# One of seven PSUM banks moves from the ring of the scores to the ring of the maxima

## Chip, cores and metric

The kernel runs on one core of a Trainium2 chip. The metric is the time of one launch on the device in microseconds (us), as a median over runs. A core has the engines TensorE (PE in the profile; its weight loads are PEld), VectorE (DVE), ScalarE (ACT), GpSimd (POOL) and SyncE (SP), which run their own instruction streams side by side and wait for each other by semaphores, and DMA queues. TensorE writes its products to PSUM, which here is used as eight banks of 512 f32 values for each of 128 partitions.

## What is computed

One transformer block on x of 2 x 1024 x 512 (f32): layer norm, attention with 32 heads of 16 and ALiBi bias, causal, with layer norm of q and k ahead of the heads, an output projection, a residual, then a layer norm and a feed-forward product with a weight that is summed from four signed binary bases.

```
x = x + attn(layernorm(x))
x = x + layernorm(x) @ W_q.T,   W_q = sum_k alphas[k] * bases[k]

attn:  q, k, v = split(clip(h @ Wqkv.T, -8, 8))
       q, k    = layer_norm(q), layer_norm(k)          # over all 512 columns, with weight and bias
       scores  = q k^T / 4 + slope[head] * (key - query), masked to key <= query
       out     = (softmax(scores) v) @ Wout.T
```

## The kernel before

The work has three stages. First come the projections of 16 tiles of 128 rows each (to about 166 us). Then come 16 **groups**, each of four heads of one of the two batch entries, over all 1024 positions (to about 636 us). The output stage closes. All engines' streams are written out by hand; nothing is scheduled by a compiler. `exp_step(s)` is what each engine does at step s; one step belongs to one **entry**.

A group's scores are cut into 12 units, pairs of a half of the queries (`h`) and a block of 128 keys (`kb`). A unit has 512, 384, 256 or 128 query columns and four heads; a score bank of 512 columns holds one head of the wide units or two heads of the narrow ones, so that a group has `NE` = 40 **entries**, numbered here 0 to 39: units 0 and 1 are entries 0 to 7, units 2 and 3 are entries 8 to 11 (two heads each), units 4 to 9 are entries 12 to 35, units 10 and 11 are entries 36 to 39. Even entries hold even heads, which lie on the lower 64 rows of the PE array, odd ones lie on the upper 64 rows.

For each entry PE forms the transposed scores as the sum of a product of `first_k` and `first_q` and one or two products of `second_k` and `second_q` (line 1068), ACT takes the exponential into `probs` (line 752, called exp here), POOL masks the diagonal blocks (line 649), and eight f32 matmuls per unit weigh V with `probs` (line 1103, `weigh`; the program has four, the profile shows eight). `weigh` of a unit comes `PV_AFTER` = 6 entries after the unit's last entry. The bias and minus the row maximum are rows of `first` and `second`.

The maximum of each row must be known before the group's scores are formed. Therefore PE also forms the scores the other way around, queries on partitions, in 38 **pieces** a group (line 1049, with two mask products of line 1045 ahead of a diagonal piece), and DVE takes their maxima (line 922) into `stats`. Pieces of group n+1 run beside entries of group n, `EARLY` = 14 entries ahead: at entry 26 of group n the pieces of group n+2 begin. There is at most one piece at an entry, always in the other half of the array. Once the 38 pieces are reduced, DVE joins them (line 892), PE turns the result (line 1117) ahead of entry 28, ACT copies it twice with a minus sign (lines 735 and 736), POOL forms the low part (line 629), and SP sends four DMAs of the shift rows into `second_q` (line 484), for which entry 0 of the next group waits.

PSUM in this stage: bank 7 collects the weighed V. The other seven are two rings. The **MAX ring** holds pieces; its bank may be written again once DVE has reduced the piece `MAX_RING` before. The **EXP ring** holds entries and, in a place of its own ahead of entry 28, the turned maxima; its bank may be written again when the occupant `EXP_RING` places before has been read by ACT (`ring_free`, line 346; `entry_place` gives the place, `turn_place` that of the turned maxima).

PE's order in a step is: if s is at `TURN_AT` = 28, the transposition; then `score(s, False)`, the entry's first product, which waits for the EXP ring; then the piece, if there is one, `score_max`, which waits for the MAX ring; then `score(s, True)`, the rest of the entry; then, after entries 1, 3, 5, 9, 13, 15, 17, 21, 25, 29, 33 and 37, `weigh`. An engine works through its stream in order, so that a wait of one of these holds up all that stand behind it.

At the seam of the stages the first eight pieces of group 0 run on PE ahead of the transposes of tile 15. `qk_clipped` counts the tiles whose q and k have left their banks (1 and 2 for even tiles, 3 and 4 for odd ones).

Of the kernel before, what the change touches and what calls it, by code (L numbers as in the profile page):

```python
# [20 lines left out]
TILES = BATCH * SEQ // P  # L21
# [61 lines left out]
NE = len(ENTRIES)  # L83
assert all(ENTRIES[k][1][0] % PAIR == k % PAIR for k in range(NE))
UNIT_END = [max(k for k in range(NE) if ENTRIES[k][0] == u) for u in range(NU)]
EXP_RING = 4
EARLY = 14
TURN_AT = NE - EARLY + 2
CYCLE = NE + 1
# [9 lines left out]
def entry_place(s):  # L99

    n, k = s // NE, s % NE
    return 1 + CYCLE * n + k + (k >= TURN_AT)


def turn_place(n):

    return 1 + CYCLE * (n - 1) + TURN_AT if n else 0
# [17 lines left out]

PIECES = max_pieces()
NM = len(PIECES)
MAX_RING = 3
STATS = 3


# [39 lines left out]
def build(nc, x, wqkv_t, qk_w, qk_b, wout_t, bases_t, alphas, bias_rows, step_rows, masks, out):  # L171
# [7 lines left out]
    def sem(name):  # L179
        return ctx.enter_context(nc.semaphore(name))  # L180
# [8 lines left out]
    with ctx:  # L189
# [81 lines left out]

        ps = ctx.enter_context(nc.psum_tensor("ps", [P, 8, BANK], F32))
        XT_BANK, QK_BANK, V_BANK, QKT_BANK = 0, (1, 3), 5, 6
        EXP_BANK, PV_BANK, MAX_BANK = 3, 7, 0
        O_BANK, YT_BANK, FF_BANK = (0, 1), (2, 3), (4, 5)


# [18 lines left out]
        qk_clipped, v_clipped = sem("qk_clipped"), sem("v_clipped")  # L296
# [49 lines left out]
        def ring_free(eng, place):  # L346

            place -= EXP_RING
            if place < 0:
# [324 lines left out]
        def _(act):  # L674
# [51 lines left out]
            def exp_step(s):  # L726
# [5 lines left out]
                if s % NE == TURN_AT % NE and 0 <= n < GROUPS:  # L732
                    act.wait_ge(max_turned, n + 1)
                    turned = ps[0:G * TPB, EXP_BANK + turn_place(n) % EXP_RING, 0:P]
                    act.activation(shift[n % 2][:], turned, ACT.Copy, scale=-1.0).then_inc(shift_hi_ready, 1)
                    act.activation(shift_hi[n % 2][:], turned, ACT.Copy, scale=-1.0).then_inc(shift_hi_ready, 1)  # L736

                if 0 <= s < GROUPS * NE:
# [6 lines left out]
                    if len(heads) == 1:  # L745
                        weights = probs[w % P_SLOTS][:, heads[0], 0:cols]
                        scores = ps[:, EXP_BANK + entry_place(s) % EXP_RING, 0:cols]
                    else:
                        weights = probs[w % P_SLOTS][:].rearrange("p (a e) t -> p e a t", a=PAIR)[:, heads[0], :, 0:cols]
                        scores = ps[:, EXP_BANK + entry_place(s) % EXP_RING, 0:PAIR * cols].rearrange(  # L750
                            "p (a t) -> p a t", a=PAIR)
# [55 lines left out]
        def _(dve):  # L807
# [96 lines left out]
            def take_max(n, m, half):  # L904

                segments, cols, z, diagonal = PIECES[m]
                bank = MAX_BANK + (NTAKE * n + TAKE_PLACE[m, half]) % MAX_RING
                scores = ps[:, bank, 0:len(segments) * cols]
# [70 lines left out]
        def _(pe):  # L979
# [51 lines left out]
            def score_max(n, m, half):  # L1031

                segments, cols, _, diagonal = PIECES[m]
                at = NTAKE * n + TAKE_PLACE[m, half]
                bank = MAX_BANK + at % MAX_RING
                if TAKE_PLACE[m, half] == 0:
                    pe.wait_ge(stack_loaded[n % STACKS], 16 * (4 + STACK_LOADS * (n // STACKS + 1)))
                if at < MAX_RING:
                    pe.wait_ge(qk_clipped, TILES - 1)
                else:  # L1040
                    pe.wait_ge(max_taken, at - MAX_RING + 1)
                if diagonal:
                    mine = slice(half * HALF_ROWS, (half + 1) * HALF_ROWS)
                    for h in range(2):
                        pe.matmul(ps[:, bank, :].rearrange("p (r h t) -> p r h t", r=G, h=2)[:, :, h, :],  # L1045
                                  late_q[h][mine, :], one_hot[mine, :, :], start=(h == 0), stop=False)
                rows = slice(half * HALF_ROWS, half * HALF_ROWS + FIRST_K)
                for r, (hp, i, key) in enumerate(segments):
                    last = pe.matmul(ps[:, bank, r * cols:(r + 1) * cols],  # L1049
                                     first_q[n % STACKS][rows, hp, i * P:(i + 1) * P],  # L1050
                                     first_k[n % STACKS][rows, hp, key:key + cols],
                                     start=not diagonal, stop=not diagonal or r == len(segments) - 1)
                last.then_inc(max_scored, 1)

            def score(s, second):
# [4 lines left out]
                kb = UNITS[u][1]  # L1060
                bank = EXP_BANK + entry_place(s) % EXP_RING
                if s % NE == 0:
# [46 lines left out]
            def exp_step(s):  # L1109
                n = (s + NE - TURN_AT) // NE  # L1110
                if s % NE == TURN_AT % NE and 0 <= n < GROUPS:
                    if n == 0:
                        pe.wait_ge(rest_ready, TILES)
                        pe.wait_ge(v_clipped, TILES)
                    ring_free(pe, turn_place(n))
                    pe.wait_ge(max_joined, n + 1)
                    pe.transpose(ps[0:G * TPB, EXP_BANK + turn_place(n) % EXP_RING, 0:P],
                                 peak[n % 2][:], ident[:]).then_inc(max_turned, 1)

                if 0 <= s < GROUPS * NE:  # L1120
                    score(s, False)

                v, n = (s + EARLY) % NE, (s + EARLY) // NE + 1
                if 0 <= n < GROUPS:
                    for m, half in PLAN[v]:
                        score_max(n, m, half)

                if 0 <= s < GROUPS * NE:
                    score(s, True)

                e = s - PV_AFTER
                if 0 <= e < GROUPS * NE:
                    u = ENTRIES[e % NE][0]
                    if e % NE == UNIT_END[u]:
                        weigh(e // NE * NU + u)
# [107 lines left out]
```

## Time and profile before

| | us |
|---|---|
| median of 3 runs | 751.24 (749.94 to 752.16) |
| profiled execution, its own time | 752.16 |
| its span, first to last instruction | 750.4 |
| PE, DVE, ACT, POOL busy | 684.3, 573.3, 414.2, 312.3 |
| entry 0 of group 0 starts on PE | 224.46 |
| entry 0 of group 5, of group 6, of group 15 starts | 356.84, 381.81, 613.47 |

The span is the time from the first to the last instruction of the program; the launch takes about 1.8 us more. "Busy" is the union of an engine's instructions. Matmuls are pipelined and overlap, in the two halves of the array above all, so that a busy PE is not one at its peak. A row of a timeline reads: start, length, engine, line, operation, output<-inputs, shapes, how many were merged in the row, and in brackets the idle time of the engine before it and what ended it.

### The profile page before, as it was taken

How to read it: one execution, taken by the hardware profiler on the slowest of the kernel's cores; microseconds unless marked ns; L12 is line 12 of the kernel's file. 1: busy time of each engine (PE TensorE's matmuls, PEld its weight loads, DVE VectorE, ACT ScalarE, POOL GpSimd, SP SyncE). 2: the span in 40 equal slices, each digit the busy share in tenths (PEclk: the TensorE clock that was granted, in tenths of full speed). 3: DMA queues.
4: the chain of work that ended last, by engine and by line, in shares of the span. 5: the costliest groups of instructions: out<-in, count | busy, mean ns of one | idle time of the engine just before them, and what ended most of it. 6: DMA issues, size and time to landing. Idle time of an engine off the chain costs nothing.

```text
span 750.4 us, 16038 instructions
## 1 busy us (share of the span) xinstructions
PE 684.3 (91%) x6096; PEld 410.7 (55%) x6096; DVE 573.3 (76%) x990; ACT 414.2 (55%) x855; POOL 312.3 (42%) x403
## 2 busy tenths in 40 slices
PE   3999999993929799999999999999999999399998
PEld 3888888871305344544444444444445442378886
DVE  6798899974929699999899979899899830176654
ACT  4133332231007788888788868788788888222221
POOL 1477677773111362542642633113222323544440
PEclk9999999995558899999999999999999999699999
DMA  8225555564676234334433442343434201444441
GB/s 286 85 76 160 154 158 169 154 182 136 190 200 184 96 104 127 106 97 118 126 96 100 119 129 74 108 132 86 122 102 120 73 23 37 124 138 138 136 150 72
DMA packets 102828, 93.64 MB, mean 125 GB/s; under 512 B 12408, under 2 KB 82680, under 8 KB 102752
## 3 DMA queue, kind: packets, MB, share of 16 engines
q1 hardware_dynamic: 100640, 90.52, 41.8%
q0 software_dynamic: 2112, 2.10, 1.2%
q8 instruction: 49, 0.80, 0.5%
q14 instruction: 27, 0.22, 0.1%
HBM read 57.44 MB, written 33.82 MB: 122 GB/s over the span
## 4 chain that ended last, share of the span: by engine, by line
PE 61%; SPq 16%; DMA 8%; DVE 6%; issue 5%; POOL 2%; ACT 2%; DVEq 0%; POOLq 0%; ACTq 0%
PE ps L1068 19%; PE ps L1103 18%; SPq L400 9%; PE ps L1049 7%; PE ps L983 5%; PE ps L985 4%; PE ps L984 4%; SPq L433 4%; DMA second_q<-shift_lo 2%; DMA x_in<-in_x 2%; PE ps L1045 2%; SPq L484 1%; PE ps L991 1%; DVE qk_stat L867 1%; DMA wout_raw<-in_wout_t 1%
## 5 line engine op out<-in xcount | busy, mean ns | idle before, releaser
L922 DVE TENSOR_REDUCE stats<-ps 128x1 f32<-128x512 f32 (+3 forms) x608 | 362.1, 656 | 68.2 <-PE ps L1049 65.0
L752 ACT ACTIVATE probs<-ps 128x512 f32<-128x512 f32 (+2 forms) x640 | 312.8, 558 | 94.4 <-PE ps L1068 88.9
L1049 PE MATMUL ps<-first_k,first_q 54*128 54x128 bf16 (+3 forms) x1152 | 225.7, 285 | 13.8 <-issue 10.9
L1068 PE MATMUL ps<-first_q,first_k 54*128 54x512 bf16 (+3 forms) x768 | 197.2, 332 | 22.5 <-DMA second_q<-shift_lo 18.1
L1068 PE MATMUL ps<-second_q,second_k 64*128 64x128 bf16 (+4 forms) x1152 | 203.2, 276 | 0.0
L1103 PE MATMUL ps<-probs,v_sb 128*32 128x512 f32 (+3 forms) x1536 | 165.0, 502 | 1.6 <-issue 0.7
L649 POOL TENSOR_SCALAR_AFFINE_SELECT probs<-probs 128x256 f32<-128x256 f32 x256 | 102.4, 406 | 143.0 <-ACT probs L752 137.6
L1068 PEld LDWEIGHTS ps<-first_q,first_k 54*128 54x128 bf16 x768 | 56.7, 95 | 149.1 <-ACT probs L752 118.9
L1049 PEld LDWEIGHTS ps<-first_k,first_q 54*128 54x128 bf16 x1152 | 93.9, 96 | 53.8 <-DVE stats L922 26.5
L1068 PEld LDWEIGHTS ps<-second_q,second_k 50*128 50x128 bf16 (+1 forms) x1152 | 92.8, 96 | 21.8 <-issue 2.6
L983 PE MATMUL ps<-wqkv_hi,xt_hi 128*128 128x512 f32 x192 | 77.3, 403 | 0.0
L985 PE MATMUL ps<-wqkv_hi,xt_lo 128*128 128x512 f32 x192 | 75.7, 394 | 0.0
L984 PE MATMUL ps<-wqkv_lo,xt_hi 128*128 128x512 f32 x192 | 75.6, 394 | 0.0
L589 POOL TENSOR_TENSOR qk<-qk,qk_gain 128x1024 f32<-128x1024 f32 x16 | 38.3, 2396 | 58.3 <-DVE qk L884 58.3
L629 POOL TENSOR_TENSOR shift_lo<-shift,shift_hi 32x128 bf16<-32x128 f32 x16 | 6.7, 422 | 126.6 <-ACT shift_hi L736 126.6
L944 DVE TENSOR_TENSOR x<-ps,x 128x512 f32<-128x512 f32 x16 | 11.0, 687 | 58.2 <-PE ps L985 58.2
L1045 PE MATMUL ps<-mask_sb 64*128 64x256 bf16 x256 | 51.0, 280 | 0.0
L1103 PEld LDWEIGHTS ps<-probs,v_sb 128*32 128x32 f32 x1536 | 30.6, 108 | 35.4 <-ACT probs L752 13.8
L581 POOL TENSOR_TENSOR parts<-rest,parts 128x1024 bf16<-128x1024 f32 x16 | 36.1, 2257 | 14.4 <-ACT parts L717 14.4
L985 PEld LDWEIGHTS ps<-wqkv_hi,xt_lo 128*128 128x128 f32 x192 | 36.6, 190 | 8.0
L984 PEld LDWEIGHTS ps<-wqkv_lo,xt_hi 128*128 128x128 f32 x192 | 36.7, 191 | 7.2
L983 PEld LDWEIGHTS ps<-wqkv_hi,xt_hi 128*128 128x128 f32 x192 | 36.7, 191 | 7.2
(79 smaller groups left out, 783.7 us busy)
## 6 DMA issues: line engine op xcount, KB each, us to landing
parts_dram<-parts SPq DMA_DIRECT2D x96, 128.0 KB, 2.2
v_dram<-v_ext SPq DMA_DIRECT2D x16, 512.0 KB, 3.4
v_sb<-v_dram SPq DMA_DIRECT2D x16, 512.0 KB, 4.2
o_dram<-o_sb SPq DMA_DIRECT2D x32, 256.0 KB
first_q<-parts_dram SPq DMA_DIRECT2D x96, 64.0 KB
first_k<-parts_dram SPq DMA_DIRECT2D x96, 64.0 KB
second_q<-parts_dram SPq DMA_DIRECT2D x96, 64.0 KB
second_k<-parts_dram SPq DMA_DIRECT2D x96, 64.0 KB
```

What stands on the lines that cost most here:

```text
L400: sp.dma_start(parts_dram[i, n, half, tt // TPB, :, :, ds((tt % TPB) * P, 2 * P)], parts[t // 2 % 2][:, n, i, :, :] .rearrange("p (a e) t ...
L589: pool.tensor_tensor(qk[t % 2][:], qk[t % 2][:], qk_gain[:], ALU.mult).then_inc(qk_scaled, 1)
L649: pool.affine_select(out=turned, in_=turned, compare_op=ALU.is_ge, fill=0.0, base=0, pattern=[[0, 2], [1, P]], channel_multiplier=-1).then ...
L752: act.activation(weights, scores, ACT.Exp, scale=SCALE).then_inc(exp_done, 1)
L922: dve.tensor_reduce(to, scores, AX.X, ALU.max).then_inc(max_taken, 1)
L983: pe.matmul(to, hi[:, c, :], w_hi[:, c, :], start=(c == 0), stop=False)
L984: pe.matmul(to, hi[:, c, :], w_lo[:, c, :], start=False, stop=False)
L985: last = pe.matmul(to, lo[:, c, :], w_hi[:, c, :], start=False, stop=(c == DC - 1))
L1045: pe.matmul(ps[:, bank, :].rearrange("p (r h t) -> p r h t", r=G, h=2)[:, :, h, :], late_q[h][mine, :], one_hot[mine, :, :], start=(h == 0 ...
L1049: last = pe.matmul(ps[:, bank, r * cols:(r + 1) * cols], first_q[n % STACKS][rows, hp, i * P:(i + 1) * P], first_k[n % STACKS][rows, hp, k ...
L1068: return pe.matmul(ps[:, bank, r * cols + first:r * cols + last], stack_k[n % STACKS][rows, heads[r] // PAIR, kb * P:(kb + 1) * P], stack_ ...
L1103: last = pe.matmul(ps[j * VW:(j + 1) * VW, PV_BANK, to:to + cols], v_sb[n % 2][:, kb, j * VW:(j + 1) * VW], probs[w % P_SLOTS][:, j, 0:col ...
```

## The change

`EXP_RING` goes from 4 to 3, `MAX_RING` from 3 to 4. The MAX ring now has banks 0 to 3, the EXP ring 4 to 6. Since bank 3 belonged to q of tile 15, the fourth piece of the program waits for the clip of that tile (16 in place of 15 of `qk_clipped`). Nothing else changes: each engine has the same instructions in the same order.

```diff
-EXP_RING = 4
+EXP_RING = 3
...
-MAX_RING = 3
+MAX_RING = 4
...
-        EXP_BANK, PV_BANK, MAX_BANK = 3, 7, 0
+        EXP_BANK, PV_BANK, MAX_BANK = 4, 7, 0
...
                 if at < MAX_RING:
-                    pe.wait_ge(qk_clipped, TILES - 1)
+                    pe.wait_ge(qk_clipped, TILES - (at < MAX_RING - 1))
                 else:
                     pe.wait_ge(max_taken, at - MAX_RING + 1)
```

What changes are the waits of PE. On PE at the start of group 0's pieces, ahead of tile 15's transposes (line 991):

```order
-L1049 MATMUL ps<-first_k,first_q 128x512 [waits qk_clipped] x2
-L1049 MATMUL ps<-first_k,first_q 128x512 [waits max_taken] x5
+L1049 MATMUL ps<-first_k,first_q 128x512 [waits qk_clipped] x3
+L1049 MATMUL ps<-first_k,first_q 128x512 [waits max_taken] x4
 L991 MATMUL ps<-ident,qk 128x128 [waits rest_ready,qk_ready]
```

Of the eight pieces five waited for a reduction, now four do.

On PE in every group but the last, the stretch from the weighing after entry 29 to entry 31 (`shift_hi_ready` counts ACT's copies of the turned maxima, `exp_done` the exps, `max_taken` the reductions):

```order
 L1103 MATMUL ps<-probs,v_sb 32x512 [waits exp_done]
 L1103 MATMUL ps<-probs,v_sb 32x512 x3
-L1068 MATMUL ps<-first_q,first_k 128x512 [waits exp_done]
-L1049 MATMUL ps<-first_k,first_q 128x512 [waits max_taken]
-L1068 MATMUL ps<-second_q,second_k 128x128
-L1068 MATMUL ps<-second_q,second_k 128x384
 L1068 MATMUL ps<-first_q,first_k 128x512 [waits shift_hi_ready]
+L1049 MATMUL ps<-first_k,first_q 128x512 [waits max_taken]
+L1068 MATMUL ps<-second_q,second_k 128x128
+L1068 MATMUL ps<-second_q,second_k 128x384
+L1068 MATMUL ps<-first_q,first_k 128x512 [waits exp_done]
```

The same instructions stand there; the wait for the place of the turned maxima moves from entry 31 to entry 30, since it is now three places back. At all other entries and pieces the names of the waits stay and only their counts change: one exp later, one reduction earlier.

## Rows read from the trace of the kernel before

**Rows 1.** The page: busy time by engine, and the chain by engine.
```profile
PE 684.3 (91%) x6096; PEld 410.7 (55%) x6096; DVE 573.3 (76%) x990; ACT 414.2 (55%) x855; POOL 312.3 (42%) x403
...
PE 61%; SPq 16%; DMA 8%; DVE 6%; issue 5%; POOL 2%; ACT 2%; DVEq 0%; POOLq 0%; ACTq 0%
```

**Rows 2.** Busy time by stretch; columns in the first row.
```profile
core 0: us, PE busy (x) PEld busy (x) DVE busy (x) ACT busy (x) POOL busy (x), PEclk, DMA share, GB/s
264.00:350.00 86.00, 86.00 (x1054) 42.29 (x1054) 78.62 (x135) 70.13 (x151) 39.68 (x68) 1.00 0.40 114
434.00:438.00 4.00, 3.89 (x27) 1.27 (x27) 1.95 (x3) 1.24 (x3) 0.41 (x1) 0.57 0.51 137
612.00:640.00 28.00, 23.99 (x261) 8.42 (x258) 1.75 (x1) 21.81 (x48) 12.05 (x25) 0.98 0.12 29
```

**Rows 3.** Timeline of PE in group 5: entries 28, 29, 32, 33, 37, 39, next 1.
```profile
374.67 0.39 PE L1068 MATMUL ps<-first_q,first_k 54*128 54x512 bf16 x1
...
375.00 0.39 PE L1068 MATMUL ps<-first_q,first_k 54*128 54x512 bf16 x1
...
377.20 0.32 PE L1068 MATMUL ps<-first_q,first_k 54*128 54x384 bf16 x1
...
377.36 0.33 PE L1068 MATMUL ps<-second_q,second_k 64*128 64x128 bf16 x2
377.42 0.32 PE L1068 MATMUL ps<-first_q,first_k 54*128 54x384 bf16 x1
377.71 0.39 PE L1049 MATMUL ps<-first_k,first_q 54*128 54x512 bf16 x1
...
378.03 1.07 PE L1103 MATMUL ps<-probs,v_sb 128*32 128x512 f32 x8
...
379.76 0.27 PE L1068 MATMUL ps<-first_q,first_k 54*128 54x256 bf16 x1
...
380.02 0.28 PE L1068 MATMUL ps<-second_q,second_k 64*128 64x128 bf16 x2
...
380.47 1.06 PE L1103 MATMUL ps<-probs,v_sb 128*32 128x512 f32 x8
...
382.15 0.37 PE L1068 MATMUL ps<-first_q,first_k 54*128 54x512 bf16 x1
```

**Rows 4.** Timeline of DVE: the reduction that frees entry 33's piece.
```profile
376.96 0.69 DVE L922 TENSOR_REDUCE stats<-ps 128x1 f32<-128x512 f32 x1 [0.35 <-PE ps L1049]
```

**Rows 5.** Timeline of ACT: exps of entries 27, 30, 34 and 38 of group 5.
```profile
374.84 0.59 ACT L752 ACTIVATE probs<-ps 128x512 f32<-128x512 f32 x1
...
377.18 0.60 ACT L752 ACTIVATE probs<-ps 128x512 f32<-128x512 f32 x1 [0.49 <-PE ps L1068]
...
379.56 0.49 ACT L752 ACTIVATE probs<-ps 128x384 f32<-128x384 f32 x1 [0.54 <-PE ps L1068]
...
381.94 0.38 ACT L752 ACTIVATE probs<-ps 128x256 f32<-128x256 f32 x1 [0.53 <-PE ps L1068]
```

**Rows 6.** Waits: engine, line, releaser, us in total, times, longest.
```profile
PEld ps L1049 <- DVE stats L922: 26.5, 62, 2.8
...
PEld ps L1068 <- DMA second_q<-shift_lo: 20.0, 6, 14.7
```

**Rows 7.** Timeline of PE: first product of entry 25 in group 15.
```profile
626.32 0.39 PE L1068 MATMUL ps<-first_q,first_k 54*128 54x512 bf16 x1
```

**Rows 8.** Timeline of ACT: exp of entry 22 in group 15.
```profile
626.49 0.60 ACT L752 ACTIVATE probs<-ps 128x512 f32<-128x512 f32 x1 [0.22 <-PE ps L1068]
```

**Rows 9.** Timeline of PE in group 0: entry 30, and the weighing after 33.
```profile
248.05 0.61 PE L1068 MATMUL ps<-first_q,first_k 54*128 54x512 bf16 x1 [3.75 <-ACT probs L752]
...
250.51 1.93 PE L1103 MATMUL ps<-probs,v_sb 128*32 128x512 f32 x8
```

**Rows 10.** Timeline of ACT: exp of entry 27 in group 0.
```profile
247.41 0.58 ACT L752 ACTIVATE probs<-ps 128x512 f32<-128x512 f32 x1
```

**Rows 11.** Timeline of PE: entry 39 of group 4, entry 0 of group 5.
```profile
355.71 0.22 PE L1068 MATMUL ps<-first_q,first_k 54*128 54x128 bf16 x1
...
356.84 0.39 PE L1068 MATMUL ps<-first_q,first_k 54*128 54x512 bf16 x1 [0.74 <-DMA second_q<-shift_lo]
```

## The prediction

> **What bounds the kernel now.** I read the page's top first, then the table by stretches, then narrow timelines of the attention stage. The page shows TensorE (PE) busy in 91% of the span and holding 61% of the chain that ended last [rows 1]. In a stretch of whole groups (264 to 350 us) PE is busy all of the time at the full granted clock, VectorE (DVE) 78.6 of 86 us, ScalarE (ACT) 70.1 [rows 2]. So PE's own order sets the pace: any moment at which its next instruction is held back moves everything after it. Busy shares cannot show such moments, since matmuls in the two halves of the array overlap and their ends are drawn late; the reader has to compare starts.
>
> I count the 40 score entries of a group from 0. Around each, PE issues: the first product of entry k (it waits for its EXP bank), one piece of the next group's maxima (waits for its MAX bank), the rest of the entry, and after entries 1, 3, 5, 9, 13, 15, 17, 21, 25, 29, 33 and 37 the eight f32 matmuls that weigh V. Before the change the first product waits for the exponential (exp) four places back, the piece for the reduction three pieces back.
>
> Group 5 is my sample; the groups 1 to 13 repeat it to a few hundredths. Entry 33: its first product starts at 377.42, the piece behind it only at 377.71, 0.06 after the end of the reduction that frees its bank (376.96 + 0.69 = 377.65), and the weighing at 378.03 [rows 3, 4]. This is the wait that the change removes. The view of waits gives it 26.5 us in 62 places [rows 6], but on weight loads, which overlap streaming; PE loses less.
>
> **What is removed.** With four MAX banks the piece of entry 33 could start with its first product, at most 0.29 earlier. At entry 37 it is 380.02 - 379.76 = 0.26 [rows 3], at 9 as much as at 33, at 21 and 25 0.04 each: a ceiling of 0.9 us a group.
>
> **What is added.** With three EXP banks entry k waits for the exp three places back. The turned maxima take a place ahead of entry 28, so entries 28 and 29 wait for exps 26 and 27, only two back, and entry 30 for the two copies that follow exp 27 on ACT, over long before it starts. From an exp's end to the product it frees I take 0.06 us, as after the reduction. ACT stood idle for PE ahead of exps 26, 30, 34 and 38 (0.49 and 0.54 us in the rows of 30 and 34 [rows 5]), so these move with PE, and the shifts add up instead of being absorbed. Present start [rows 3] against the end of the exp that is needed then [rows 5] plus 0.06:
> - 29: 375.00 against 374.84 + 0.59 + 0.06 = 375.49. Its unit ends 0.49 later (28's own wait lies inside this).
> - 33: 377.42 against 377.18 + 0.60 + 0.06 = 377.84. Its two products stream 0.16 each (377.36 - 377.20), and the weighing follows 0.1 behind: 378.26 instead of 378.03, 0.23 later. Here the new wait swallows the one removed.
> - 37: 379.76 against 379.56 + 0.49 + 0.06 = 380.11. From its second product (380.02) to the weighing (380.47) it needs 0.45, and 0.11 ahead of that: 380.67, 0.20 later.
> - 1 of the next group: 382.15 against 381.94 + 0.38 + 0.06 = 382.38: 0.23 later.
> - 13, read in the same way: 0.24 later. 9: its exp frees it at 361.81, but its piece now waits for DVE until 361.95: 0.03 earlier. 21 and 25: 0.04 earlier each, all that stays of the gain.
> Sum 0.49 + 0.23 + 0.20 + 0.23 + 0.24 - 0.11 = 1.28 us a group; in groups 1 to 13 16.6 us. Unknown is what a late first product costs the unit's end. Below, it costs only what the piece's start moves: 0.36 + 0.13 + 0.09 + 0.23 + 0.03 - 0.14 = 0.70. Above, it costs the bare wait and nothing is returned: 0.49 + 0.42 + 0.35 + 0.23 + 0.39 + 0.15 = 2.03. I take the value between, since in entries 33 and 37 the entry's own products, not the piece, then end the unit.
>
> **Group 15 has no pieces** beside it, so no gain, and PE already runs into ACT. Entry 25 starts at 626.32; the exp of 22 ends at 626.49 + 0.60, which frees it at 627.15, 0.83 later [rows 7, 8]. Entry 33 reads the same, 0.84. Ten such places of 0.1 to 0.84, less what an output copy that is awaited anyway hides at 9 and 21: 4.0 us (bounds: these two alone, 1.7; ten of this size, 8.3). Group 14 has no pieces from entry 26 on: 29 gives 0.5, 33 0.84, 37 0.4, its front 0.15: 1.9 us.
>
> **Group 0** has a special place. PE scored entry 29 at 242.7 and weighed after it, then stood still until 248.05, because ACT waited for a weight from memory and only then made exp 27 (247.41 + 0.58) [rows 9, 10]. With three banks entry 29 needs exp 27, so its two products (0.43 each at the half clock granted there) and the weighing (1.9 there [rows 9]) fall behind the stall: 2.8 us. Later entries of the group add 0.4, earlier ones are hidden: 3.2 us, bounds 0.5 (half-speed work hides beside ACT's) and 3.5.
>
> **What gives time back.** Seven groups start late because the shift rows, sent after the turned maxima, have not landed: group 5's entry 0 starts 1.13 us after group 4's entry 39 where 0.12 is enough, released by that DMA [rows 11]; the starts in the seven groups read in this way give 0.19, 1.01, 0.11, 1.95, 0.79, 1.57 and 0.43 (groups 3, 5, 7, 8, 10, 12, 14). The view of waits has 20.0 us in 6 places, 14.7 of it ahead of group 0 [rows 6]. The maxima are turned ahead of entry 28's product, so the transfer does not move, while the waits at 29, 33 and 37 put 0.92 us more over it. Covered: 0.19 + 0.92 + 0.11 + 0.92 + 0.79 + 0.92 + 0.43 = 4.3 us, and where some wait stays entry 1 loses nothing: another 0.5.
>
> **Costed at nothing:** the start. The eight early pieces wait once less, so tile 15's transposes come some 0.6 us (a reduction) earlier, but SyncE's queue works through stores and loads until past 207 us whatever they do; the fourth piece's changed wait is for a clip that DVE does before its first reduction anyway. Without that cover it is a gain of 0.6.
>
> Sum: 16.6 + 4.0 + 1.9 + 3.2 - 4.3 - 0.5 = +20.9 us on the profiled execution's 752.16, which is 0.92 above the median of the runs, 751.24. On the median: 772.1.
>
> **Rivals.**
> 1. *The relief of DVE wins* (faster): entries 9, 33 and 37, 0.9 us a group in 14 groups, 12.6, less about 3.9 that late shift rows take back: 742.5. It decides if exps end 0.4 us or more earlier, against the product that needs them, than I read. For it: DVE is busier than ACT [rows 2]. Against it: five entries a group start before the end of the exp they would need. The Trainium skill (Perfetto Trace Analysis, Identifying the Most-Contended Engine) says to optimize the engine with the highest occupancy first; of the two that share these banks that is DVE, and by that rule the bank should pay there. The compared starts speak against it. 5%.
> 2. *The waits only change places*: the unit ends with its piece, 0.70 a group, 9.1 + 4.0 + 1.9 + 3.2 - 4.8: 764.6. 12%.
> 3. *The clock falls.* More short stops in PE's stream might lower it. One fall stands in the stage, 434 to 438 us at a mean of 0.57 [rows 2], 1.7 us of full speed lost; 15 of them: 772.1 + 26 = 798. In group 15 PE already stops this often, at 0.98, so 5%. The Trainium skill (TensorE: Matmul & The Clock Gate, A second HAM failure mode) tells of a kernel whose cycling through PSUM banks idled PE so often that the clock swung between its two levels; the stretches here show none of it yet.
> 4. *The two cancel* and the time stays: the loss would have to be a tenth. 2%.
> 5. *The bare waits count* (2.03 a group): 782. 5%.
>
> **Chances and range.** My forecast has 71%, with bounds of its own of about 766 to 778. The range takes in most of rival 2 and reaches towards 5: 763 to 781. Slower by over 0.3% (about what a measurement of this kernel can tell from no change) 93%, within 2%, faster 5%.
>
> **What the profile after would show.** Pieces hardly wait for DVE any more; first products start 0.06 us behind an exp at entries 1, 13, 29, 33 and 37; from entry 28 to the next entry 1 8.6 us instead of 382.15 - 374.67 = 7.48 [rows 3]; smaller waits for the shift rows; in group 0 entry 29 behind the stall at 248; the granted clock as now. If entries 33 and 37 stay where they were within their unit, rival 1 holds; if the weighing starts only 0.1 later, rival 2; if the clock drops, rival 3.

## The result, and the profile after

| | before | after |
|---|---|---|
| median of the runs, us | 751.55 (4 runs, 749.94 to 752.16) | 771.11 (4 runs, 769.95 to 771.86) |
| profiled execution, its own time / span | 752.16 / 750.4 | 771.41 / 769.7 |
| ratio of the times | | 1.0261, 95% interval 1.0244 to 1.0277 |

The change costs 19.6 us. The forecast was a loss of 20.9 us and a time of 772.1 us, counted from the 751.24 us of the first three runs.

The page of the changed kernel, by engine, and its chain by engine (before in [rows 1]):

```profile
PE 695.8 (90%) x6096; PEld 413.0 (54%) x6096; DVE 574.6 (75%) x990; ACT 415.4 (54%) x855; POOL 313.2 (41%) x403
...
PE 62%; SPq 15%; DMA 6%; DVE 5%; issue 5%; ACT 4%; POOL 2%; DVEq 0%; POOLq 0%; ACTq 0%
```

DVE and ACT do the same work in more time. The one figure of the page that points to the cause is ACT's share of the chain, 4% instead of 2%. The view of waits says more (before in [rows 6]; before had 118.9 us in 162 places for PE's weight loads that wait for exps):

```profile
PEld ps L1068 <- ACT probs L752: 135.3, 225, 6.0
...
PEld ps L1049 <- DVE stats L922: 17.3, 32, 2.8
PEld ps L1068 <- DMA second_q<-shift_lo: 16.8, 2, 16.1
```

Waits for DVE fell from 62 places to 32, waits for exps rose from 162 to 225, and of the six waits for the shift rows two are left, the large one ahead of group 0 among them. The totals hide where the waits for DVE lie. In the kernel before 18.4 of the 26.5 us, in 34 places, stand ahead of 224.4 us, at pieces that PE forms before entry 0 of group 0. In its whole groups, from 260 to 612 us, there is only this:

```profile
PEld ps L1049 <- DVE stats L922: 7.7, 27, 0.3
```

That is two places in a group, of 0.3 us each. In the changed kernel none of the 32 places lies in this stretch; all of its 17.3 us stand ahead of group 0.

Timeline of PE in group 6 of the changed kernel, entries 29, 33 and 37, and entry 1 of group 7 (before in [rows 3]):

```profile
409.89 0.39 PE L1068 MATMUL ps<-first_q,first_k 54*128 54x512 bf16 x1 [0.25 <-ACT probs L752]
...
410.38 0.39 PE L1068 MATMUL ps<-first_q,first_k 54*128 54x512 bf16 x1
410.39 0.39 PE L1049 MATMUL ps<-first_k,first_q 54*128 54x512 bf16 x1
...
410.92 1.06 PE L1103 MATMUL ps<-probs,v_sb 128*32 128x512 f32 x8
...
413.22 0.33 PE L1068 MATMUL ps<-first_q,first_k 54*128 54x384 bf16 x1
413.22 0.39 PE L1049 MATMUL ps<-first_k,first_q 54*128 54x512 bf16 x1
...
413.65 1.06 PE L1103 MATMUL ps<-probs,v_sb 128*32 128x512 f32 x8
...
415.74 0.28 PE L1068 MATMUL ps<-first_q,first_k 54*128 54x256 bf16 x1
...
418.20 0.39 PE L1068 MATMUL ps<-first_q,first_k 54*128 54x512 bf16 x1
```

Timeline of ACT, the exps of entries 27, 30, 34 and 38 there (before in [rows 5]):

```profile
409.74 0.59 ACT L752 ACTIVATE probs<-ps 128x512 f32<-128x512 f32 x1
...
412.57 0.60 ACT L752 ACTIVATE probs<-ps 128x512 f32<-128x512 f32 x1 [0.94 <-PE ps L1068]
...
415.19 0.49 ACT L752 ACTIVATE probs<-ps 128x384 f32<-128x384 f32 x1 [0.77 <-PE ps L1068]
...
417.77 0.38 ACT L752 ACTIVATE probs<-ps 128x256 f32<-128x256 f32 x1 [0.72 <-PE ps L1068]
```

Add start and length of an exp and compare with a product: 409.74 + 0.59 = 410.33, and 29 starts at 410.38; 412.57 + 0.60 = 413.17, and 33 starts at 413.22; in the same way 415.68 and 37 at 415.74, 418.15 and 1 at 418.20. Four first products start 0.05 to 0.06 us behind the exp three entries (at 29 two) back. The piece at 413.22 starts with its first product; before it trailed by 0.29. And ACT, which holds PE up, stands idle for PE just before (0.94 us ahead of exp 30, 0.49 before the change): the two take turns in waiting. That is what a ring that is one bank too short looks like.

Where the 19.3 us between the spans lie, by PE's first products of entry 0 (read from timelines; group 1 at 255.44 and 258.77, group 14 at 588.59 and 602.48, group 15 at 613.47 and 629.70, entry 39 of group 15 at 634.91 and 655.22):

| stretch | before, us | after, us | difference | forecast |
|---|---|---|---|---|
| up to group 0 | 224.46 | 224.60 | +0.1 | 0 |
| group 0 | 30.98 | 34.17 | +3.2 | +3.2 |
| groups 1 to 13 | 333.15 | 343.71 | +10.6 | +12 |
| group 14 | 24.88 | 27.22 | +2.3 | +1.9 |
| group 15 to its last entry | 21.44 | 25.52 | +4.1 | +4.0 |
| the rest of the span | 115.5 | 114.5 | -1.0 | 0 |

(The forecast for the groups 1 to 13 was 16.6, less 4.3 and 0.5.) Groups that wait for no DMA repeat to 0.01 us. Here is the weighing after entry 29 in groups 5 and 6 of the kernel before:

```profile
375.53 1.07 PE L1103 MATMUL ps<-probs,v_sb 128*32 128x512 f32 x8
...
400.61 1.07 PE L1103 MATMUL ps<-probs,v_sb 128*32 128x512 f32 x8
```

And in group 7 of the changed kernel (group 6 has it at 410.92, above):

```profile
437.33 1.07 PE L1103 MATMUL ps<-probs,v_sb 128*32 128x512 f32 x8
```

A group takes 26.41 us instead of 25.08: 1.33 us more, and 1.28 were forecast.

The stage's clock, by stretch (before in [rows 2]):

```profile
264.00:350.00 86.00, 84.61 (x1003) 40.30 (x1002) 74.79 (x128) 67.27 (x144) 41.88 (x72) 1.00 0.37 106
434.00:438.00 4.00, 3.75 (x34) 1.03 (x31) 3.96 (x8) 3.19 (x8) 1.39 (x2) 1.00 0.49 146
```

More short stops did not lower it: from 255.5 to 655 us it is 1.00, the start of group 8 (444.04) included, where the clock fell in the kernel before. In group 0 it is 0.80, and 0.81 before.

### The profile page after: what moved, and what is told of

The parts are those of the page before. It is cut to its first block, busy times and chain, and to the rows that moved or that the text cites. A ratio compares the mean times of both kernels' runs of the same rounds, so it can differ in the third digit from the quotient of the medians.

```text
span 769.7 us, 16038 instructions
## 1 busy us (share of the span) xinstructions
PE 695.8 (90%) x6096; PEld 413.0 (54%) x6096; DVE 574.6 (75%) x990; ACT 415.4 (54%) x855; POOL 313.2 (41%) x403
## 4 chain that ended last, share of the span: by engine, by line
PE 62%; SPq 15%; DMA 6%; DVE 5%; issue 5%; ACT 4%; POOL 2%; DVEq 0%; POOLq 0%; ACTq 0%
PE ps L1068 22%; PE ps L1103 19%; SPq L400 8%; PE ps L1049 6%; PE ps L983 4%; PE ps L985 4%; PE ps L984 4%; SPq L433 4%; ACT probs L752 3%; DMA x_in<-in_x 2%; PE ps L1045 2%; PE ps L991 1%; DVE qk_stat L867 1%; DMA wout_raw<-in_wout_t 1%; DVE qk L863 1%
## 5 line engine op out<-in xcount | busy, mean ns | idle before, releaser
L1068 PE MATMUL ps<-first_q,first_k 54*128 54x512 bf16 (+3 forms) x768 | 211.1, 330 | 30.3 <-DMA second_q<-shift_lo 16.1
L1049 PE MATMUL ps<-first_k,first_q 54*128 54x128 bf16 (+3 forms) x1152 | 221.7, 284 | 14.4 <-issue 11.3
L1068 PE MATMUL ps<-second_q,second_k 64*128 64x128 bf16 (+4 forms) x1152 | 212.7, 274 | 0.0
L1068 PEld LDWEIGHTS ps<-first_q,first_k 54*128 54x128 bf16 x768 | 60.1, 94 | 177.1 <-ACT probs L752 135.3
L1049 PEld LDWEIGHTS ps<-first_k,first_q 54*128 54x128 bf16 x1152 | 92.7, 96 | 39.2 <-DVE stats L922 17.3
L1068 PEld LDWEIGHTS ps<-second_q,second_k 50*128 50x128 bf16 (+1 forms) x1152 | 98.8, 95 | 23.4 <-issue 2.7
```

Source lines behind the costliest of these rows:

```text
L1049: last = pe.matmul(ps[:, bank, r * cols:(r + 1) * cols], first_q[n % STACKS][rows, hp, i * P:(i + 1) * P], first_k[n % STACKS][rows, hp, k ...
L1068: return pe.matmul(ps[:, bank, r * cols + first:r * cols + last], stack_k[n % STACKS][rows, heads[r] // PAIR, kb * P:(kb + 1) * P], stack_ ...
```

## The experiments

Twelve kernels. My theory: the loss is the wait of PE's first products for exps three places back, each paid in full because PE sets the pace, and the fourth MAX bank returns next to nothing. Each result stands beside runs of the kernel before on the same chip, whose median lay between 748.6 and 750.9; a time that is set against the changed kernel is set against its 771.11.

### 1. Three EXP banks, still three MAX banks

```diff
-EXP_RING = 4
+EXP_RING = 3
...
-        EXP_BANK, PV_BANK, MAX_BANK = 3, 7, 0
+        EXP_BANK, PV_BANK, MAX_BANK = 4, 7, 0
```

> One half of the change alone: three EXP banks, still three MAX banks; bank 3 holds nothing. My theory (the loss is the waits of PE's first products for exps three places back; the fourth MAX bank returns almost nothing): about 773, since only the 0.1 to 0.2 us a group at entries 9, 21 and 25 is missing against the changed kernel's 771.1. Rival (the fourth MAX bank does return its 0.9 us a group, and the exp waits cost more than I think): about 780.

Measured: 770.86 us (before 749.79), ratio 1.0287 (1.027 to 1.0304). The weighing after entry 29, in groups 6 and 7 of this kernel:

```profile
409.74 1.06 PE L1103 MATMUL ps<-probs,v_sb 128*32 128x512 f32 x8
...
436.24 1.06 PE L1103 MATMUL ps<-probs,v_sb 128*32 128x512 f32 x8
```

26.50 us a group instead of 26.41. The fourth MAX bank is worth 0.09 us a group, and with or without it the kernel takes 771 us. The loss is the EXP bank's. I had expected 773. The 1.2 us that the 13 groups lost in this profile came back in group 0, which took 32.67 us (224.84 to 257.51) and not 34.17, as its stop ended earlier (248.49) and the clock was back at full earlier (252.5 against 255.5). The two ratios to the kernel before, 1.0287 and 1.0261, differ by 2 us, and the medians of the kernel before beside them differ by 1.8.

### 2. The kernel before, with each reduction of DVE halved

```diff
+                if len(segments) == 1:
+                    scores = scores[:, 0:cols // 2]
+                elif len(segments) == PAIR:
+                    scores = scores[:, :, 0:cols // 2]
+                else:
+                    scores = scores[:, :, :, 0:cols // 2]
                 dve.tensor_reduce(to, scores, AX.X, ALU.max).then_inc(max_taken, 1)
```

> The kernel before, with each reduction of DVE over the first half of its columns only (the maxima are then those of half of the keys; left out is the other half), so that no piece waits for a bank. It gives the price of the DVE waits without touching the EXP ring. My theory: 0.6 to 0.9 us a group over 14 groups, less what late shift rows take back: 744 (742 to 747). Rival (the 26.5 us of the view of waits are all lost time): 725 to 730. Rival (DVE waits are hidden by the end of the entry's own products): 750 to 751.

Measured: 745.66 us (before 749.79), ratio 0.994 (0.9918 to 0.9962): 4.1 us. The weighing after entry 29 in groups 8 and 9, between which no group waits for its shift rows:

```profile
452.76 1.07 PE L1109 MATMUL ps<-probs,v_sb 128*32 128x512 f32 x8
...
477.50 1.06 PE L1109 MATMUL ps<-probs,v_sb 128*32 128x512 f32 x8
```

Between the two the view of waits names DVE nowhere, so the edit does what it should. A group takes 24.74 us against 25.08 before, measured in the same way: the waits for DVE cost 0.34 us a group, not my ceiling of 0.9. (From entry 0 to entry 0 after a late start it is 24.45, 434.19 to 458.64, against 24.97, so 0.5 at most.) The shift rows land no earlier, so more groups wait for them:

```profile
PEld ps L1074 <- DMA second_q<-shift_lo: 29.2, 10, 23.5
```

Ten waits instead of six. The largest, 23.5 us, is the one ahead of group 0 (14.7 before); the other nine make 5.7 us, where the other five made 5.3. The profiled execution is the slowest of its ten (749.57 us). The 26.5 us of the view of waits were never 26.5 us of time: 18.4 of them lie ahead of group 0, and the 8 us in the groups were worth 0.3 to 0.5 us a group.

### 3. The changed kernel, with each reduction of DVE halved

The edit is that of 2.

> The changed kernel with the same halved reductions (half of the keys left out of the maxima). My theory: DVE holds nothing any more that sets the time, 770 to 771.5, as the changed kernel. Rival (the 17.3 us of weight loads that the view after still puts down to DVE are time of PE): 755 to 762.

Measured: 770.79 us, ratio to before 1.029 (1.0269 to 1.0311), 26.41 us a group (409.79 to 436.20) as with full reductions. With three EXP banks DVE holds nothing in the groups. The view of waits still names it in 27 places with 9.3 us here, and in 32 with 17.3 us in the changed kernel, all ahead of group 0.

### 4. The changed kernel, with shorter exps

```diff
-                        weights = probs[w % P_SLOTS][:, heads[0], 0:cols]
-                        scores = ps[:, EXP_BANK + entry_place(s) % EXP_RING, 0:cols]
+                        some = cols // 2 if s >= NE else cols
+                        weights = probs[w % P_SLOTS][:, heads[0], 0:some]
+                        scores = ps[:, EXP_BANK + entry_place(s) % EXP_RING, 0:some]
```

> The changed kernel with ACT's exps over the first half of the columns in the entries of one head, from group 1 on (the other half of the weights stays as it was). It shortens what the first products wait for and nothing on PE or DVE. My theory: 0.38 us less at entry 29, 0.22 at 33, 0.16 at 37, 0.15 at 9, nothing at 1 and 13 whose exps are not shortened: 0.9 us a group in 14 groups, 12.7; about 4 of it goes back to waits for the shift rows; groups 14 and 15 return about 5: 757. Rival (the exps are not what holds PE): 771.

Measured: 755.94 us (before 749.79), ratio 1.0095 (1.0073 to 1.0117), 15.2 below the changed kernel's median. The weighing after entry 29 in groups 6 and 7:

```profile
404.19 1.07 PE L1104 MATMUL ps<-probs,v_sb 128*32 128x512 f32 x8
...
429.64 1.06 PE L1104 MATMUL ps<-probs,v_sb 128*32 128x512 f32 x8
```

25.45 us: 0.96 less, 0.91 expected. Together with 3: in the changed kernel less work for DVE gives nothing, and less work for ACT, whose own busy share is the smaller one, gives 15 us. What shorter exps would give in the kernel before was not tried.

### 5 to 7. Cover for the shift rows, and group 0's stop, in the kernel before

5 is `EARLY = 16` in place of 14. 6 is the edit below. 7 is both.

```diff
-WEIGHTS_AT = [NE * 2 // 3 + 5 * c for c in range(DC)] + ...
+WEIGHTS_AT = [NE * 4 // 3 + 5 * c for c in range(DC)] + ...
```

> The kernel before with the pieces 16 entries ahead instead of 14, so that the maxima are joined, turned and sent two entries (about 1.2 us) earlier against entry 0. It gives the shift rows more cover without any wait on exps. My theory (the time that the changed kernel got back, 4 to 6 us, was wait for the shift rows): the waits of seven groups, 6.05 us, fall to about 1, 746; if the granted clock also stays up at 434 us, 744.5. Rival (these waits only show what SyncE's queue or the memory is late with, and move along): 750 to 752.

> The kernel before with ACT's first copies of the output weight 27 entries later (entry 13 of group 1 instead of entry 26 of group 0), so that ACT does not stand at 242.6 for a weight that lands at 246.9. Theory: the stop of PE of 4.8 us in group 0 goes, the next group is then held by its shift rows: 746. Rival (something else, the stacks or V, is late in its place): 750 to 751.

> Both edits on the kernel before. If the two gains are separate: 739 to 741. If the second only moves the stop of group 0 to the shift rows of group 1 and the first relieves these, it may be 738.

Measured: 5 took 753.57 us (before 750.89), ratio 1.0041 (1.0019 to 1.0064); 6 took 745.35, 0.9939 (0.9917 to 0.9961); 7 took 749.92, 0.9996 (0.9969 to 1.0024). My expectation for 5, and with it that for 7, was wrong: 5 is slower than the kernel before by 0.4%, where I had 746, and 7 is as fast as it, where I had 739 to 741. PE's waits in 5:

```profile
PE ps L1068 <- DMA second_q<-shift_lo: 13.4, 1, 13.4
...
PE ps L1049 <- DMA second_k<-in_bias_rows: 8.1, 8, 1.6
```

The waits for the shift rows are gone but for the one ahead of group 0, as expected. In their place the first piece of each stack waits for the last of its own DMAs, 8.1 us in 8 places; that wait is not among PE's in the kernel before. Two entries earlier is also two entries earlier for the stack, and SyncE issues its loads one by one (in the chain of this kernel SyncE's queue runs from 386 to 400 us ahead of such a wait). Of the two values tried 14 is the better one; that it is the best was not shown. My rival for this run, that these waits move along, is the one that fits, though the time came out above its 750 to 752. In 7 the same pieces wait in 9 places, for 9.3 us, and the clock fell to half around two of these stops, of 2.00 us (to 396.54) and 1.49 us (to 426.19).

6 is right: without ACT's stop group 0 takes 25.54 us instead of 30.97, and the kernel gains 5.5 us, as forecast.

### 8. The changed kernel with the same late copies

> The changed kernel with the late copies of the output weight. My theory says that the changed kernel loses 3.2 us in group 0, because entry 29 waits for an exp behind ACT's stop and PE then does it and a weighing after the stop. Without the stop both go: 8 us under the changed kernel, 763, and about 3 us more gain than the kernel before has from the same edit. Rival (group 0's loss is that of any group): the same gain as there, 766.

Measured: 765.84 us (before 750.89), ratio 1.0205 (1.0179 to 1.0231). The two readings of it part. By the median the edit gives 5.3 us, no more than in 6, as the rival has it. By the stretch it is mine: group 0 took 34.17 us in the changed kernel and 26.39 here, 7.8 less, where in the kernel before the edit gave 5.4; but this profiled execution entered group 0 1.8 us later (226.39) and spent 1.0 us more behind the groups. Of the 2.4 us that the edit gives more here than in 6, 0.8 is the weight of group 0, which landed later in the changed kernel's profile. One profile each does not settle how much of the rest reaches the end.

### 9. A bank of its own for the turned maxima

```diff
-EXP_RING = 4
+EXP_RING = 3
...
-    n, k = s // NE, s % NE
-    return 1 + CYCLE * n + k + (k >= TURN_AT)
+    return s
...
-        EXP_BANK, PV_BANK, MAX_BANK = 3, 7, 0
+        EXP_BANK, PV_BANK, MAX_BANK, TURN_BANK = 4, 7, 0, 3
...
+            if place >= EXP_RING:
+                eng.wait_ge(exp_done, place - EXP_RING + 1)
...
-                    ring_free(pe, turn_place(n))
+                    if n:
+                        pe.wait_ge(shift_hi_ready, 2 * n)
```

> Three EXP banks, three MAX banks, and bank 3 for the turned maxima alone, which so far take a place of the EXP ring ahead of entry 28. Entries 28 and 29 then wait for the exps three places back like all others. My theory (part of the loss is this two-back wait: 0.49 us at entry 29 in each group, and 2.8 us in group 0, where it puts entry 29 behind ACT's stop): 7.3 + 2.8 less about 3 that waits for the shift rows take back, 764 against the changed kernel's 771. Rival (the next wait, at entry 33, takes up what 29 leaves): 768 to 771.

Measured: 764.45 us (before 748.58), ratio 1.0201 (1.016 to 1.0241). Entries 28 and 29 of group 6 here, and the weighing:

```profile
406.10 0.39 PE L1061 MATMUL ps<-first_q,first_k 54*128 54x512 bf16 x1
...
406.43 0.39 PE L1061 MATMUL ps<-first_q,first_k 54*128 54x512 bf16 x1
...
406.96 1.07 PE L1096 MATMUL ps<-probs,v_sb 128*32 128x512 f32 x8
```

29 follows 28 by 0.33 us, as before the change (374.67 and 375.00 [rows 3]), where the changed kernel has 0.49 and 28 itself late; a group takes 26.01 us (406.96 to 432.97). Against experiment 1, which has the same rings, that is 0.49 less, the amount expected. The seventh bank does far more here than as a fourth MAX bank. The 2.8 us that I had put down for group 0 do not show: entry 29 and its weighing (243.81 and 244.35) stand ahead of ACT's stop again, but the stop ended at 249.84, 1.8 us later than in the kernel before, and group 0 took 32.70 us, as in experiment 1.

### 10. The opposite move: five EXP banks, two MAX banks

```diff
-EXP_RING = 4
+EXP_RING = 5
...
-MAX_RING = 3
+MAX_RING = 2
...
-        EXP_BANK, PV_BANK, MAX_BANK = 3, 7, 0
+        EXP_BANK, PV_BANK, MAX_BANK = 2, 7, 0
```

> The opposite move: five EXP banks, two MAX banks. A piece then waits for the reduction two pieces back: 0.43 + 0.69 + 0.06 = 1.18 us for each pair, so that a unit of four pieces takes about 3.1 us instead of 2.5. My theory (both rings are just deep enough as they stand, and the first that PE runs into sets the loss): about 3 us a group, 785, and a gain of 1 to 2 us in group 15 inside it. Rival (ScalarE's ring is the one that matters, and one more bank there pays): 745.

Measured: 795.96 us (before 748.58), ratio 1.0625 (1.0585 to 1.0664).

```profile
PEld ps L1049 <- DVE stats L922: 96.2, 202, 2.8
```

202 waits for DVE instead of 62, and 29.06 us a group (420.23 to 449.29 between the weighings after entry 29): 4.0 more, I had 3. The direction holds and the size is a third off; I had counted the extra time of the wide units alone. Group 15, without pieces, is faster by 0.8 us (20.68). The kernel loses 47 us and not 14 times 4.0, as of the waits for the shift rows only the one ahead of group 0 is left. So four and three is the optimum of the splits tried, and both neighbours lose.

### 11 and 12. All seven banks as EXP ring once no pieces come

```diff
+def exp_bank(place):
+
+    if place < TAIL_AT:
+        return MAX_RING + place % EXP_RING
+    at = (place - TAIL_AT) % (EXP_RING + MAX_RING)
+    return at if at < MAX_RING else MAX_RING + (TAIL_AT - EXP_RING + at - MAX_RING) % EXP_RING
...
+TAIL_AT = entry_place((GROUPS - 1) * NE - EARLY + 2)
...
-            place -= EXP_RING
+            if TAIL_AT <= place < TAIL_AT + MAX_RING:
+                eng.wait_ge(max_taken, NTAKE * GROUPS)
+                return
+            place -= EXP_RING if place < TAIL_AT else EXP_RING + MAX_RING
```

11 is this and the late copies on the kernel before; 12 is this on the changed kernel.

> A candidate that may beat both: the kernel before with the late copies of the output weight (as in the run of that name) and, from entry 28 of group 14 on, where no pieces come any more, all seven banks as EXP ring. My theory: the late copies give 5.5 us as before, and in group 15 PE's waits for exps (entries 9, 13, 21, 25, 37) go, 1.5 to 2 us: 743.5. Rival (ACT bounds group 15 itself, deeper banks only fill): 745.5.

> The changed kernel (three EXP, four MAX banks) with the seven-bank EXP ring from entry 28 of group 14 on. It prices my term for groups 14 and 15 (4.0 and most of 1.9 us). My theory: these 5.9 us come back, and the 1.5 to 2 us that the kernel before loses there as well: 763.5. Rival (the loss of group 15 is smaller, the rest is elsewhere): 767 or more.

Measured: 11 took 741.93 us (before 748.58), ratio 0.9913 (0.988 to 0.9945), the fastest of all kernels here. 12 took 763.95, ratio 1.0196 (1.0161 to 1.0232): 7.2 below the changed kernel's median. In 12 group 15 takes 20.3 instead of 25.5 us and group 14 24.9 instead of 27.2, in 11 group 15 takes 20.3 instead of 21.4. Busy times over group 15, in 12 and in the changed kernel:

```profile
626.20:646.50 20.30, 19.02 (x218) 6.56 (x214) 1.75 (x1) 19.49 (x43) 6.29 (x17) 1.00 0.15 37
```

```profile
629.70:655.20 25.50, 24.05 (x218) 8.02 (x214) 0.70 (x1) 20.24 (x42) 6.32 (x16) 1.00 0.12 27
```

ACT, the fourth figure pair, is busy 19.49 of 20.30 us: with deep banks it bounds this group. That fits with 11 gaining 1.1 us there and not the 1.5 to 2 I had expected.

## Why the prediction held, and where it did not

- **The loss at entries 29, 33, 37, 1 and 13.** Right in place and size. By how much each weighing moved within its group: 0.49 at 29, 0.23 at 33, 0.20 at 37, 0.25 at 1, 0.26 at 13, and 0.03, 0.04 and 0.03 less at 9, 21 and 25. Forecast: 0.49, 0.23, 0.20, 0.23, 0.24 and 0.11 in all. Experiments 1, 3, 4 and 9 show that it is the exps.
- **The return from the fourth MAX bank.** Right that it is swallowed: 0.09 us a group. The ceiling of 0.9 us was too high: without any wait on DVE the kernel before gains 0.3 to 0.5 a group. The prediction discounts the 26.5 us of the view of waits because they are waits of weight loads; it did not see that 18.4 of them lie ahead of group 0.
- **Rival 1** (the relief of DVE wins) is out by experiments 1 and 3. **Rival 2** (the unit ends with its piece, 764.6) is out, since the weighing at 33 moved by 0.23, not by 0.13. **Rival 3** (the clock falls): from group 1 to the end of group 15 it stayed at 1.00. The 0.98 that the prediction puts beside group 15 is of a stretch that runs to 640 us; the group itself (613.5 to 634.9) had 1.00. **Rival 4** (the two cancel) is out by the time. **Rival 5** (bare waits): 1.33, not 2.03. By the Trainium skill (Perfetto Trace Analysis, Identifying the Most-Contended Engine) DVE, the busier of the two, was the one to relieve first. In the kernel before relieving it did give 4.1 us (experiment 2); with three EXP banks it gives 0.3 us, within the noise (experiment 3), and shortening ACT's work gives 15 (experiment 4).
- **Group 15 and the end of group 14.** 4.1 and 2.3 against 4.0 and 1.9; experiment 12 takes them back.
- **Group 0.** The sum of 3.2 came out by luck, as two of its steps did not. Entry 29 and its weighing did fall behind the stop:

```profile
242.67 0.39 PE L1068 MATMUL ps<-first_q,first_k 54*128 54x512 bf16 x1 [0.25 <-ACT probs L752]
...
248.95 0.60 PE L1068 MATMUL ps<-first_q,first_k 54*128 54x512 bf16 x1 [5.67 <-ACT probs L752]
...
249.91 1.93 PE L1103 MATMUL ps<-probs,v_sb 128*32 128x512 f32 x8
251.78 0.60 PE L1068 MATMUL ps<-first_q,first_k 54*128 54x512 bf16 x1
```

  From 248.95 to entry 30 at 251.78 is 2.83, forecast 2.8. But the stop ended 0.9 us later than in [rows 9], since the weight landed later in this execution, and from entry 30 to the next group PE took 0.4 us less, not 0.4 more, as more of it ran at the full clock. The two cancel within 0.1. In experiment 1, which has the same EXP ring and whose stop ended as early after the start of group 0 as in the kernel before (23.65 and 23.59 us), group 0 lost 1.7 us.
- **What gives time back** was the mis-sized term. The forecast had 4.3 us of cover for the shift rows and 0.5 at entry 1, 4.8 in all. 13 groups at 1.33 us make 17.3 us, and 10.6 were lost, so 6.7 came back. The step that failed is the assumption that the transfers land as late after the turn as in the one execution read. The last of the four landed 9.16, 8.79 and 8.32 us after the turn ahead of groups 8, 12 and 5 in the kernel before, and 6.82, 7.24 and 9.07 us after it in the changed one. Of 6.05 us of waits at group starts 0.83 stayed, in group 5, so 5.2 went; groups 8 and 12 (1.95 and 1.57) start without any wait, where 0.92 of cover should have left a part. And the fall of the clock at 434 us did not come, which had cost 1.57 us: from its start to entry 12 group 8 had taken 8.54 us (434.11 to 442.65), group 5 only 6.96 (356.84 to 363.80). I had left it out of the sum. So the groups 1 to 13 lost 10.6 us and not 12. The last stretch, behind the groups, took 1.0 less, for which I had nothing.
- **Costed at nothing**, the start: 0.1 us.

## What to carry to other kernels

When two consumers share the banks of one producer that sets the pace, do not go by busy shares nor by the totals of waits: set each start of the producer against the end of the consumer's work that would free its buffer with one buffer fewer and with one more, and sum only what moves the end of the unit. A consumer that is less busy may need the deeper ring, as ACT does here; I put it down to its work coming in bursts right before the producer turns to something else, which no run tried by itself. And an occupant that passes through a ring once a round (here the turned maxima) shortens the ring for its neighbours. Where a stage has a part in which one of the consumers is silent, give its buffers to the other there.

## What the runs showed of the hardware

- The fall of the granted clock to half at 434.3 us in the kernel before came with a start of group 8 that had waited 1.68 us idle for its shift rows (434.11). The changed kernel had no wait at the start of group 8 and a granted clock of 1.00 there. In the kernel of experiment 2 group 10 started 2.0 us after entry 39 and the clock fell 1.4 us later; group 12 of the kernel before and groups of experiments 6 and 11, which started 1.4 to 1.7 us after entry 39, show no fall. The length of the stop alone does not decide it. PE in experiment 7, with a fall to half from 427 to 430.4 us, and in experiment 5, where the clock stayed at 1.00:

```profile
426.19 0.39 PE L1049 MATMUL ps<-first_k,first_q 54*128 54x512 bf16 x1 [1.49 <-DMA second_k<-in_bias_rows]
```

```profile
506.40 0.39 PE L1049 MATMUL ps<-first_k,first_q 54*128 54x512 bf16 x1 [1.64 <-DMA second_k<-in_bias_rows]
```

  That the wait is the cause is argued, not tried.
- With three EXP banks the groups repeat to 0.01 us and the runs of the changed kernel lie within 2 us (769.95 to 771.86), those of the others with this ring within 1.2 to 3.1; the kernel before scatters more (745.9 to 754.2 over all its runs). I read this as its group starts, which depend on when a DMA lands, where the extra 1.3 us of each group hides that; no run tried it.
- The same four DMAs of the shift rows land 1.7 to 5.4 us after their issue in the changed kernel, with a median of 2.4 (1.7 to 5.1 and 2.9 before). The same transfer, ahead of group 8, landed 2.3 us earlier after the turn in one profile than in the other, so a single profile gives such a wait only to a microsecond or two.
